# A merged layer of four in-order engines: each producer one step ahead of its consumer, scores two steps sooner, gate and up products in alternate steps

## The edit

On every engine, the attention pieces are put at other places of the block: the transposes of the exponentials (`turn_exp`) and the copy (`keep_exp`) are in the same block as their exponential, in its fourth and fifth step; the scores of block u+1 are issued two `go` steps before the end of block u on PE; the exponential is one step behind its maximum. The output projection, the reciprocal of the sums and the residual come earlier in the batch. The FFN is rewritten as generators begun at fixed steps (weights at 5, rows at 33 + 18b, hidden at 40 + 18b, half batches at 60 + 9x) that advance one step at a time. The gate product of a row tile stands in one step and its up product in the next, the SiLU one step behind the gate, the product one step behind both. The blocks go from 50 to 48 (225 steps to 216), and the second layer's operands start at step 159 instead of 166. The arithmetic is the same.

```diff
@@ -461,18 +461,18 @@
         step(project_pe(0), STEPS)
         scores(0)
         for u, g, a, go in blocks(project_pe, beside):
-            if 0 < u <= TOTAL:
-                turn_exp(u - 1)
             go(0, 2)
-            if a in (1, 2) and 1 <= g <= B:
-                values(g - 1, 2 * a - 2)
-                values(g - 1, 2 * a - 1)
+            if a < 2 and 1 <= g <= B:
+                values(g - 1, 2 * a)
+                values(g - 1, 2 * a + 1)
+            if a == 2 and 1 <= g <= B:
+                project(g - 1)
             go(2, 3)
-            if a == 3 and 1 <= g <= B:
-                project(g - 1)
-            go(3, 5)
+            if u < TOTAL:
+                turn_exp(u)
             if u + 1 < TOTAL:
                 scores(u + 1)
+            go(3, 5)
 
     def on_dve(beside):
         def softmax(u):
@@ -502,11 +502,11 @@
             if u < TOTAL:
                 softmax(u)
             go(0, 1)
-            if a == 0 and 2 <= g <= B + 1:
-                residual(g - 2)
+            if a == 0 and 1 <= g <= B:
+                sums(g - 1)
             go(1, 4)
             if a == 2 and 1 <= g <= B:
-                sums(g - 1)
+                residual(g - 1)
             if u == 2:
                 ahead.complete_dve()
             go(4, 5)
@@ -536,25 +536,25 @@
         act.wait_ge(s_bq, 1)
         step(project_act(0), STEPS)
         for u, g, a, go in blocks(project_act, beside):
+            go(0, 1)
             if u < TOTAL:
                 softmax(u)
-            go(0, 1)
-            if 0 < u <= TOTAL:
-                keep_exp(u - 1)
             go(1, 3)
-            if a == 2 and 1 <= g <= B:
+            if a == 1 and 1 <= g <= B:
                 keep_out(g - 1)
-            go(3, 5)
+            go(3, 4)
+            if u < TOTAL:
+                keep_exp(u)
+            go(4, 5)
 
     def on_pool(beside):
         step(project_pool(0), STEPS)
         for u, g, a, go in blocks(project_pool, beside):
-            go(0, 1)
-            if a == 0 and 2 <= g <= B + 1:
-                pool.wait_ge(s_Y, g - 1)
-                pool.wait_ge(s_bias, g - 1)
-                pool.tensor_tensor(sh.x(g - 2), sh.x(g - 2), Y, ALU.add).then_inc(s_add, 1)
-            go(1, 4)
+            if a == 3 and 1 <= g <= B:
+                pool.wait_ge(s_Y, g)
+                pool.wait_ge(s_bias, g)
+                pool.tensor_tensor(sh.x(g - 1), sh.x(g - 1), Y, ALU.add).then_inc(s_add, 1)
+            go(0, 4)
             if a == 1 and g < B:
 
                 pool.wait_ge(s_xh, g + 1)
...
@@ -721,13 +722,13 @@
 
     def hidden_pe(b):
 
-        yield from blank(13)
+        yield from blank(11)
         pe.wait_ge(s_xq, b + 1)
         turn("rows")
         for i in range(NT):
             m = pe.transpose(psT[:, i * P:(i + 1) * P], xq[:, i * P:(i + 1) * P], sh.ident)
         m.then_inc(s_xqt, 1)
-        yield
+        yield from blank(2)
         pe.wait_ge(s_xqT, b + 1)
         for i in range(NT):
             n = NT * b + i
@@ -736,35 +737,36 @@
             else:
                 pe.wait_ge(s_wT, 2)
             pe.matmul(psG[:, 0:FF], xqT[:, i * P:(i + 1) * P], wT["wg"][:, 0:FF], start=True, stop=True).then_inc(s_gate, 1)
+            yield
             if n:
                 pe.wait_ge(s_prod, n)
             pe.matmul(psU[:, 0:FF], xqT[:, i * P:(i + 1) * P], wT["wu"][:, 0:FF], start=True, stop=True).then_inc(s_up, 1)
-            yield from blank(3)
+            yield
 
     def hidden_act(b):
-        yield from blank(14)
+        yield from blank(12)
         act.wait_ge(s_xqt, b + 1)
         if b:
             act.wait_ge(s_up, NT * b)
         act.activation(xqT, psT, ACT.Copy).then_inc(s_xqT, 1)
-        yield
+        yield from blank(2)
         for i in range(NT):
             n = NT * b + i
             act.wait_ge(s_gate, n + 1)
             if n >= 2:
                 act.wait_ge(s_prod, n - 1)
             act.activation(g_[i % 2], psG[:, 0:FF], ACT.Silu).then_inc(s_sil, 1)
-            yield from blank(3)
+            yield from blank(2)
 
     def hidden_dve(b):
         yield from quantise_dve(dve, hm[b % 2], T // 16, tmps_a, s_xstep, b, [(s_hm, 2 * b + 2)], (s_xq, b) if b else ())
-        yield from blank(7)
+        yield from blank(6)
         for i in range(NT):
             n = NT * b + i
             dve.wait_ge(s_up, n + 1)
             dve.wait_ge(s_sil, n + 1)
             dve.tensor_tensor(h_[b % 2][:, i * FF:(i + 1) * FF], psU[:, 0:FF], g_[i % 2], ALU.mult).then_inc(s_prod, 1)
-            yield from blank(3)
+            yield from blank(2)
 
     def hidden_pool(b):
         yield from blank(9)
@@ -772,51 +774,52 @@
         yield
 
 
-    IDLE, ROWS = 5, 38
-
-    def first(rows, hidden, weights):
-
-
-        yield from blank(IDLE)
-        w = weights()
-        for _ in range(ROWS - IDLE):
...
+    WEIGHTS, ROWS, HIDDEN, MAIN, CYCLE = 5, 33, 40, 60, 18
+    ENDS = MAIN + CYCLE * B + 12
+
+    def together(weights, rows, hidden, half):
+
+        begun = []
+        for f in range(ENDS):
+            if f == WEIGHTS:
+                begun.append(weights())
+            for first, cycle, n, make in ((MAIN, CYCLE // 2, HALVES, half), (HIDDEN, CYCLE, B, hidden), (ROWS, CYCLE, B, rows)):
+                k, r = divmod(f - first, cycle)
+                if r == 0 and 0 <= k < n:
+                    begun.append(make(k))
+            for x in begun:
+                step(x)
             yield
-        now, then, side = rows(0), rows(1), hidden(0)
-        for _ in range(8):
-            step(now)
...
+    def half_pe(x):
...
+        yield from blank(11)
+        turn_tile(0)
+        yield from blank(2)
+        turn_tile(1)
+        project(0)
+        yield from blank(2)
+        project(1)
+        yield
...
+    def half_act(x):
+        yield from blank(12)
+        for i in range(2):
...
+    def half_dve(x):
+        yield from quantise_dve(dve, half(x), 2 * FF // 16, tmps_b[x % 2], s_hstep, x, [(s_prod, 2 * x + 2)], (s_hq, x - 1) if x >= 2 else ())
+        if x % 2:
+            b = x // 2
+            yield from blank(7)
             dve.wait_ge(s_proj, 4 * (b + 1))
             if b:
                 dve.wait_ge(s_add, b)
             dve.tensor_tensor(tiles(Y), tiles(psY), over(sh.row("gb0", b), NT), ALU.mult).then_inc(s_Y, 1)
-
+            yield
+
+    def half_pool(x):
+        yield from blank(9)
+        quantise_pool(pool, hq[x % 2], 2 * FF // 16, tmps_b[x % 2], s_hstep, x, s_hq, (s_turn, 2 * (x - 1)) if x >= 2 else ())
+        if x % 2:
+            b = x // 2
+            yield from blank(11)
+            pool.wait_ge(s_Y, b + 1)
+            pool.tensor_tensor(sh.x(b), sh.x(b), Y, ALU.add).then_inc(s_add, 1)
+        yield
+
...
+    on_pe = lambda: together(weights_pe, none, hidden_pe, half_pe)
+    on_act = lambda: together(weights_act, rows_act, hidden_act, half_act)
+    on_pool = lambda: together(weights_pool, rows_pool, hidden_pool, half_pool)
...
-    FREE = 166
+    FREE = 159
-    ahead.blocks = 50
+    ahead.blocks = 48

```

More of the change, by code:

```diff
@@ L391, in project_act @@
         act.activation(hT, psA, ACT.Identity, bias=sh.chan["sa0"][:, b:b + 1], scale=sh.chan["ca0"][:, b:b + 1]).then_inc(s_hT, 1)
-        yield from blank(2)
+        yield from blank(3)
         act.wait_ge(s_qmm, b + 1)
@@ L684, in rows_act @@
     def rows_act(b):
-        yield from blank(3)
+        yield from blank(4)
         act.wait_ge(s_shift, b + 1)
@@ L701, in rows_pool @@
         pool.tensor_tensor(shift, nmean, rstd, ALU.mult).then_inc(s_shift, 1)
-        yield from blank(4)
+        yield from blank(3)
         m = hm[b % 2]
@@ L772, in hidden_pool, with weights_pe, weights_act, turn_tile @@
         yield
-    IDLE, ROWS = 5, 38
-    def first(rows, hidden, weights):
-        yield from blank(IDLE)
-        w = weights()
-        for _ in range(ROWS - IDLE):
-            step(w)
-            yield
-        now, then, side = rows(0), rows(1), hidden(0)
-        for _ in range(8):
-            step(now)
-            yield
[L789 to L812, removed]
+    WEIGHTS, ROWS, HIDDEN, MAIN, CYCLE = 5, 33, 40, 60, 18
[11 more added lines that the diff above has]
+                step(x)
+            yield
+    def weights_pe():
+        for k, n in enumerate(names):
+            yield from blank(9)
+            pe.wait_ge(s_wq, k + 1)
+            turn("weights")
+            for i in range(3):
+                m = pe.transpose(psT[:, i * P:(i + 1) * P], wr[n][:, i * P:(i + 1) * P], sh.ident)
+            m.then_inc(s_wturn, 1)
+            yield from blank(2)
+    def weights_act():
+        for k, n in enumerate(names):
+            yield from blank(10)
+            act.wait_ge(s_wturn, k + 1)
+            act.activation(wT[n], psT[:, 0:FP], ACT.Copy).then_inc(s_wT, 1)
+            yield
+    def half_pe(x):
+        def turn_tile(i):
             pe.wait_ge(s_hq, x + 1)
@@ L817, in turn_tile, with project @@
             m.then_inc(s_turn, 1)
```

(15 more changed lines are left out.)

## The program it belongs to

```python
x = x + ga * attn(h)     # h = layernorm(x) * (1 + ca) + sa
#   attn: qkv = h @ Wqkv + bqkv; softmax(q @ k.T * scale) @ v; then @ Wout + bout
x = x + gb * ffn(h)      # h = layernorm(x) * (1 + cb) + sb
#   ffn: xq, wq quantised to FP4 in blocks of 16 along the last dim, 352 hidden channels
#   hid = silu(gate) * up;  fp4_linear(hid, w_down)
```

## Baseline

| what | us |
|---|---|
| median of three | 1134.03 |
| profiled execution | 1133.09 |
| its span | 1131.8 |
| PE / DVE / ACT / POOL busy in the span | 899.8 / 753.2 / 645.6 / 407.5 |
| mean granted PE clock | 0.904 of full speed |
| first exponential of the first layer starts | 48.9 |
| last exponential of the first layer starts | 290.7 |
| last residual add of the FFN (L909) starts | 411.5 |

### Its profile

The page is one execution under the profiler, slowest core; times in us unless marked ns, Lnnn a source line. Parts: engine busy times, 40 slices in busy tenths (PEclk is TensorE's granted clock), DMA queues, the critical chain, the costliest instruction groups (busy, mean ns, idle before and its releaser), DMA issues.

```text
span 1131.8 us, 25480 instructions
## 1 busy us (share of the span) xinstructions
PE 899.8 (80%) x9999; PEld 547.3 (48%) x9999; DVE 753.2 (67%) x1784; ACT 645.6 (57%) x1144; POOL 407.5 (36%) x664
## 2 busy tenths in 40 slices
PE   3486777676656557989898998989899877988988
PEld 1243444344434344656565565656556553534444
DVE  7364645645886757786867777686877846576653
ACT  4355564453453243666576656566665664776866
POOL 2113324234456764553537354544513221001000
PEclk8697887888887665999999999999999998999999
DMA  5000000000003152625244343525263200000000
GB/s 136 19 1 1 0 1 1 0 1 0 1 1 96 39 128 63 167 63 143 59 119 112 90 115 89 139 61 160 53 152 93 61 2 1 10 10 20 1 20 19
DMA packets 70698, 63.60 MB, mean 56 GB/s; under 512 B 30600, under 2 KB 62824, under 8 KB 70576
## 3 DMA queue, kind: packets, MB, share of 16 engines
q1 hardware_dynamic: 70064, 61.90, 20.7%
q10 hardware_dynamic: 512, 0.02, 0.0%
HBM read 34.02 MB, written 27.36 MB: 54 GB/s over the span
## 4 chain that ended last, share of the span: by engine, by line
PE 41%; DVE 10%; issue 4%; ACT 4%; POOL 1%; SPq 1%; DMA 1%; DVEq 0%; POOLq 0%; ACTq 0%
PE bank L2042 11%; PE bank L1623 6%; PE bank L1598 3%; PE bank L1563 2%; PE bank L1571 2%; PE bank L1579 2%; PE bank L1560 2%; PE bank L1553 2%; DVE bank L1706 1%; ACT 4g L2100 1%; PE bank L1631 1%; PE bank L1589 1%; DVE 4f L2136 1%; PE bank L1586 1%; DVE roots L1272 1%
## 5 line engine op out<-in xcount | busy, mean ns | idle before, releaser
L1784 ACT ACTIVATE ET<-bank 64x512 f32<-64x512 f32 x128 | 75.6, 590 | 102.0 <-PE bank L1589 101.2
L1779 ACT ACTIVATE ET<-bank 128x768 f32<-128x768 f32 x128 | 103.2, 807 | 2.3
L2123 DVE TENSOR_TENSOR act<-4f,act 128x512 f16<-128x512 f32 x96 | 66.4, 691 | 57.3 <-ACT act L2090 57.1
L1716 DVE TENSOR_REDUCE mo<-bank 128x4 f32<-128x512 f32 x128 | 87.9, 687 | 3.8 <-PE bank L1563 3.7
L1623 PE MATMUL bank<-ET,vv 128*32 128x128 f32 (+2 forms) x1792 | 89.1, 323 | 0.8 <-DVE O L1741 0.8
L1706 DVE TENSOR_TENSOR bank<-bank,W 128x256 f32<-128x256 f32 x128 | 54.7, 427 | 51.8 <-PE bank L1553 51.8
L1711 DVE TENSOR_TENSOR bank<-bank,WT 128x256 f32<-128x256 f32 x128 | 55.3, 432 | 50.2 <-PE bank L1579 50.1
L2090 ACT ACTIVATE act<-4f 128x512 f16<-128x512 f32 x96 | 60.6, 631 | 28.3 <-DVE 4f L2136 26.2
L1725 DVE TENSOR_REDUCE mo<-bank 128x3 f32<-128x384 f32 x128 | 70.1, 548 | 0.0
L1724 DVE TENSOR_REDUCE mo<-bank 128x3 f32<-128x384 f32 x128 | 70.1, 547 | 0.0
L481 DVE TENSOR_REDUCE nm<-bank 128x1 f32<-128x512 f32 x32 | 22.1, 691 | 70.7 <-PE bank L434 70.6
(11 more groups left out here) (377 smaller groups left out, 2557.5 us busy)
## 6 DMA issues: line engine op xcount, KB each, us to landing
ring<-scr_q SPq DMA_DIRECT2D x16, 324.0 KB
QO<-scr_q SPq DMA_DIRECT2D x16, 324.0 KB
ring<-scr_a SPq DMA_DIRECT2D x16, 252.0 KB
KA<-scr_a SPq DMA_DIRECT2D x16, 252.0 KB
ring<-scr_k SPq DMA_DIRECT2D x16, 168.0 KB
KB<-scr_k SPq DMA_DIRECT2D x16, 168.0 KB
scr_a<-dk SPq DMA_DIRECT2D x8, 288.0 KB, 2.6
X<-in_x SPq DMA_DIRECT2D x8, 256.0 KB, 5.2
```

Of the source, the lines that this page charges most:

```text
L1716: dve.tensor_reduce(tiles(mo[g % 2][:, x * NT * NT:(x + 1) * NT * NT])[:, :, NT - 1], tiles(psD), AX.X, ALU.max).then_inc(s_ra, 1)
L1779: act.activation(ET[n % NE][:, T:SEG * P], psXT[:, 0:NP * P], ACT.Exp).then_inc(s_expo, 1)
L1784: act.activation(to[0:HB, :], psDT[0:HB, :], ACT.Exp)
L2123: dve.tensor_tensor(lo, f32_[f % 3], hi, ALU.subtract).then_inc(s_lo, 1)
```

## Forecast, written ahead of the run

No engine was taken as the limit, but hand-overs between in-order lists. Nine fewer steps (13 us) plus shorter waits (24) minus table loads (6) gave 31 us off: 1103 us, range 1076 to 1128.

## Timing with the edit

New time over old: 0.938, so faster.

The kernel after takes 1061.86 us (median of four, 1059.56 to 1064.74) against 1132.75 us, the median of four runs of the kernel before in the same comparison: a ratio of 0.938, 95% interval 0.9357 to 0.9402. It is 71 us faster; 31 were forecast.

A forecast was written before the change was run, and what follows sets the result against it.

The forecast's parts named there:

- DVE's 45.4 us in front of the product: Middle of the loop, kernel before: DVE was said to stand 45.4 us in all for the SiLU.
- PE's 28.0 us in front of the gate product: Middle of the loop, kernel before: PE was said to stand 28.0 us for the SiLU before the next gate product.
- second term: FFN batches: shorter waits give back 3 us of 33.6 us a batch, over 8 batches 24 us.
- little comes back there: Tail, 345 to 400 us: DVE and POOL busy 37 and 40 of 55 us on second-layer operands, little gain.
- Nine steps fewer: Loop of 225 steps cut to 216, most in the lighter start, at about 1.5 us each: 13 us off.
- More table loads: ACT: six table changes a batch instead of four, 13 us over about five batches, about half showing: 6 us lost.
- the bad case: Loads between maximum and exponential, PE clock staying lower: over 1 us more a batch, 1146 us; slower by over 1%: 0.06.

## Afterwards

### Why the prediction was wrong

The direction and the mechanism were right: waits between in-order lists bound the stage, and distance between producer and consumer takes them away. The size, 31 us, was less than half of the 71 measured. The prediction added up three terms; this is what each measured. Two of the waits that it named were also read a little too large: of DVE's 45.4 us in front of the product, 39.8 were for the SiLU and 5.5 for the up product, and of PE's 28.0 us in front of the gate product 24.5 were for the SiLU. No term was worked out from them.

**The main cause.** ACT called the exponential in the step of its maximum, which DVE computed right behind the scores, so ACT stood still through that chain and held up the SiLU behind it, for which PE's next gate product and DVE's product wait. One step between maximum and exponential is the largest single piece. With it taken back in the changed kernel (the scores already back at their old place) the time rose from 1067.6 to 1099.7 us, 32 us. With it put alone into the kernel before, the time fell by 22.7 us, PE's wait for the SiLU fell from 24.5 to 5.2 us and ACT's for the maxima from 65.4 to 29.9; with the scores two steps sooner besides, the time fell by 32.1. The worth of a piece depends on what else is in place: the scores' two steps were worth 5.7 us in the changed kernel and 9.4 in the old one with its exponential moved. The timeline of the kernel before shows one such chain (start, length, engine, instruction, idle before):

```profile
240.63 1.02 PE L434 MATMUL bank<-ring 128*128 128x512 f32 x2
...
241.70 0.69 DVE L481 TENSOR_REDUCE nm<-bank 128x1 f32<-128x512 f32 x1 [3.15 <-PE bank L434]
...
242.42 0.69 ACT L520 ACTIVATE raw<-bank,nm 128x512 f32<-128x512 f32 x1 [1.36 <-DVE nm L481]
243.01 0.19 ACT L520 ACTIVATION_READ_ACCUMULATOR raw<-bank,nm 128x1 f32 x1
243.22 1.28 ACT L756 ACT_TABLE_LOAD   x1
244.51 0.46 ACT L756 ACTIVATE g<-bank 128x352 f32<-128x352 f32 x1
...
245.03 0.86 PE L738 MATMUL bank<-wgT,xqT 128*128 128x352 f32 x2 [2.94 <-ACT g L756]
245.08 0.53 DVE L766 TENSOR_TENSOR h<-bank,g 128x352 f32<-128x352 f32 x1 [2.26 <-ACT g L756]
```

From the scores at 240.63 to the product at 245.08, DVE, then ACT, then PE and DVE again stand for one another, one after the other. In the kernel after, the scores are followed by their maximum only five microseconds later. Neither the maximum nor DVE's product nor the exponential stands idle, and the exponential's table load runs beside the maximum. What is left is a wait of PE for DVE's product:

```profile
190.56 1.02 PE L434 MATMUL bank<-ring 128*128 128x512 f32 x2
...
194.82 1.28 ACT L520 ACT_TABLE_LOAD   x1
195.46 0.68 DVE L481 TENSOR_REDUCE nm<-bank 128x1 f32<-128x512 f32 x1
196.06 0.51 DVE L768 TENSOR_TENSOR h<-bank,g 128x352 f32<-128x352 f32 x1
196.17 0.69 ACT L520 ACTIVATE raw<-bank,nm 128x512 f32<-128x512 f32 x1
...
196.62 0.56 PE L743 MATMUL bank<-wuT,xqT 128*128 128x352 f32 x1 [2.00 <-DVE h L768]
```

**The step that failed: 3 us back of 33.6 us a batch.** This second term, 24 us in all, was mis-sized. A batch fell to 26.3 us, that is 7.3 us and 51.1 us over the seven measured intervals, and 19.1 us more fell off before the first add at 176.3 us. The prediction said that the waits overlap and cannot be added, which is true, and then put down a small guess. The profile had a bound: DVE, the engine with the least slack that the clock doesn't touch, was busy 99 of 178 us, so its pace allowed a stage up to 44% shorter, about 15 us of a batch. Half of that came: the batch became 22% shorter, with DVE busy 78% of 49 to 236 us and 88% of the last 74 us of it. DVE's own time did not stay what it was: it was busy 144.9 us over those 187, against 135.4 us over the 242 that the same 32 exponentials took before.

Both parts of the change gave something: all attention pieces alone 43.4 us, the rewritten FFN alone 25.0 us. Gate and up in alternate steps, which the change's name puts forward, gave at most a few: put back in one step, 1064.6 against 1061.9 us, with overlapping intervals. The whole old chain of gate, SiLU and product cost 8.1 us. The other 17 us or so of the FFN's part (its even pace, POOL's add four steps behind the vector product it needs, and so on) were not taken apart. The traces show where most of it lies: behind the last exponential. From there to the last add the time went from 120.8 us to 105.9, while with the attention pieces alone it was 123.4, and with the old chain of gate, SiLU and product in the changed kernel still 108.0. The prediction had said of the end of this stretch that little comes back there. The second layer's operands, which begin seven steps earlier, may have a share in it; that was not tested.

**Nine steps fewer, put at 13 us.** This was wrong in kind. The first FFN add is issued in step 90 before and 89 after, the last in 216 and 215: up to there one step was saved. The other eight stand behind the last add, where the whole remainder of the kernel shrank by 3.3 us (720.3 to 717.0). The gain before the first add came not from fewer steps but from shorter ones. With the attention pieces alone, and no step fewer, the first add came at 160.2 us.

**More table loads, put at 6 us lost.** The count was right: 15 in front of exponentials and 15 in front of SiLUs from 49 to 236 us, against 10 and 10 before, ten more as the prediction had it. Their cost was not isolated. The changed kernel with scores and exponential put back at their old places has only 10 in front of exponentials, and is 38 us slower than the changed one, so the loads' cost is small beside the waits. By the Trainium skill, "ScalarE: Activation LUTs", section "What ACT_TABLE_LOAD costs", a load takes about 1283 ns, and a drain of about 1380 ns comes with every switch. The first is what every trace here shows. The second is not seen here: in the first chain above the instruction ahead of the load ends at 243.20 us, the load begins at 243.22 and the SiLU at 244.51, 1.29 us later, and the measurement decides.

**The clock, named only for the bad case.** The prediction took 0.84 as given and saw in the clock only a way to lose. The clock rose with the gain: 0.97 from 105 to 162 us and 1.00 from 162 to 236 us, with PE busy 61 of 74 us in the latter. The mean gate matmul fell from 668 to 488 ns. By the Trainium skill, "TensorE: Matmul & The Clock Gate", section "What's actually happening", the clock follows how busy the engine has been; the trace agrees, since the same products packed closer ran at the higher level. How much of the 71 us is this feedback stays open. PE is busy 30.6 us less, but how much of that lay on the path was not measured. Matmuls added to the kernel before made it slower (1140.7 against 1134.0 us) and did not raise its clock over the stretch (0.78, 0.84 and 0.84 in three windows from 105 to 290 us, where it had 0.81, 0.78 and 0.90), so they could not price it. Some gain needs no better clock: with the exponential alone moved, the first add came 4.9 us sooner with the clock from 105 to 171 us at 0.82 in both kernels.

### What to carry to other kernels

Where in-order engines share a static schedule, look for chains in which one instruction after another is "released" by the one just ahead on another engine, with a third consumer queued behind it. Moving the one link that also holds unrelated work (here the exponential, with the SiLU behind it: 22.7 to 32.1 us) may give more than moving its producer (the scores: 5.7 to 9.4 us). How far the busiest engine is from being full bounds such a change from above; here about half of that room was won. Check in which step each batch's last instruction stands before counting a shorter loop as a gain.

### What the hardware showed unexpectedly

The granted clock of TensorE rose from 0.78 to 1.00 in the middle of the loop by reordering alone. Added TensorE work did not do it: with matmuls put in that compute nothing used, its busy time from 105 to 290 us went from 129.3 to 139.5 us (the three windows summed), and the clock there stayed at 0.78, 0.84 and 0.84, where the kernel before has 0.81, 0.78 and 0.90.

The same VectorE instruction took longer in the changed kernel. The add of 128x704 in the quantising took 955 ns in the mean before (49 to 291 us) and 1375 after (49 to 236 us):

```profile
L599 DVE TENSOR_TENSOR qb_u<-qb_u,qb_w 128x704 f32<-128x704 f32 x8 | 7.6, 955 | 0.0
L599 DVE TENSOR_TENSOR qb_u<-qb_u,qb_w 128x704 f32<-128x704 f32 x9 | 12.4, 1375 | 0.1
```

One of them, at 192.95 us of the changed kernel, took 1.99 us beside a 128x512 add of POOL that had begun 0.02 us before it and took 1.27 us; the one at 245.52 us of the kernel before took 0.88. So part of the higher share of DVE's busy time is not more work. No run tested the cause.
